# Three-layer cross network (CIN) in fp32: layer inputs kept in PSUM, 13 single split tiles a block instead of 12 in pairs, low parts two groups later

**Trace summary.** The page is one execution under the profiler, slowest core; times in us unless marked ns, Lnnn a source line. Parts: engine busy times, 40 slices in busy tenths (PEclk is TensorE's granted clock), DMA queues, the critical chain, the costliest instruction groups (busy, mean ns, idle before and its releaser), DMA issues.

```text
span 704.8 us, 6635 instructions
## 1 busy us (share of the span) xinstructions
PE 675.2 (96%) x2012; PEld 363.2 (52%) x2012; DVE 596.2 (85%) x351; ACT 205.9 (29%) x230; POOL 218.5 (31%) x143
## 2 busy tenths in 40 slices
PE   6788989999999999999999999999999999899997
PEld 5743444555455545555455545555555545354455
DVE  7667759998899889989999989988999997987581
ACT  1133133322242224222432225313322243123221
POOL 6378860068888100088688000000000000000000
PEclk9898999999999999999999999999999999999999
DMA  7699967996599539974799449962998269900000
GB/s 206 174 229 231 237 207 168 233 220 173 138 230 234 177 98 236 234 216 133 156 232 234 148 132 234 236 195 82 226 233 257 76 161 234 237 17 1 0 0 2
DMA packets 50501, 120.99 MB, mean 172 GB/s; under 512 B 11346, under 2 KB 22956, under 8 KB 50373
## 3 DMA queue, kind: packets, MB, share of 16 engines
q1 hardware_dynamic: 42951, 115.88, 66.0%
q10 hardware_dynamic: 3212, 3.77, 1.7%
q0 software_dynamic: 4320, 1.11, 1.6%
HBM read 118.17 MB, written 4.91 MB: 175 GB/s over the span
## 4 chain that ended last, share of the span: by engine, by line
PE 81%; DMA 11%; SPq 3%; DVE 3%; issue 1%; ACT 0%; DVEq 0%; ACTq 0%
PE banks L999 75%; DMA x0b<-x_dram 6%; DMA x0rep<-in_tbl_dram 2%; DMA x_dram<-turned 2%; DVE prod L896 2%; DMA x0rep<-x_dram 2%; PE banks L1086 1%; PE banks L951 1%; SPq L462 1%; PE banks L1080 1%; SPq L409 1%; PE banks L1079 1%; PE banks L956 1%; DVE low L852 1%; SPq L455 0%
## 5 line engine op out<-in xcount | busy, mean ns | idle before, releaser
L999 PE MATMUL banks<-prod,w_whole 128*128 128x512 f32 (+1 forms) x1056 | 472.3, 599 | 6.5 <-DVE prod L896 6.5
L896 DVE TENSOR_TENSOR prod<-x0rep,xk 128x2048 f32<-128x2048 f32 (+1 forms) x161 | 360.1, 2274 | 30.8 <-ACT xk L659 14.6
L999 PEld LDWEIGHTS banks<-prod,w_whole 128*128 128x128 f32 (+1 forms) x1056 | 201.4, 192 | 235.1 <-issue 225.7
L557 POOL DMA_INDIRECT emb<-in_tbl_dram,ids_sb x135 | 217.6, 1612 | 168.1 <-PE banks L956 114.0
L695 ACT ACTIVATE high<-prod 128x2048 fp32r<-128x2048 f32 x48 | 91.7, 1910 | 220.0 <-DVE prod L896 134.3
L852 DVE TENSOR_TENSOR low<-prod,high 128x2048 fp32r<-128x2048 f32 x48 | 109.9, 2289 | 29.1 <-ACT high L695 29.0
L999 PE MATMUL banks<-high,w_high 128*128 128x512 f32 x192 | 76.9, 481 | 0.0
L659 ACT ACTIVATE xk<-banks,bias 64x512 f32<-64x512 f32 x64 | 43.7, 683 | 91.5 <-PE banks L999 91.0
L896 DVE TENSOR_TENSOR prod<-x0b,x0a 117x2048 f32<-117x2048 f32 (+1 forms) x28 | 56.6, 2022 | 9.5 <-DMA x0b<-x_dram 9.5
L999 PE MATMUL banks<-high,w_low 128*128 128x512 f32 x192 | 59.6, 392 | 0.0
L999 PE MATMUL banks<-low,w_high 128*128 128x512 f32 x192 | 52.2, 394 | 7.2 <-DVE low L852 7.2
(11 more groups left out here) (78 smaller groups left out, 185.8 us busy)
## 6 DMA issues: line engine op xcount, KB each, us to landing
x0rep<-x_dram SPq DMA_DIRECT2D x312, 256.0 KB, 9.6
x0b<-x_dram SPq DMA_DIRECT2D x49, 468.0 KB
x0a<-x_dram SPq DMA_DIRECT2D x7, 468.0 KB
emb<-in_tbl_dram,ids_sb POOLq DMA_INDIRECT x135
x_dram<-turned SPq DMA_DIRECT2D x12, 156.0 KB
w_whole<-in_L_rec_w_dram SPq DMA_DIRECT2D x4, 256.0 KB, 3.3
x0rep<-in_L_rec_w_dram SPq DMA_DIRECT2D x6, 128.0 KB, 3.4
w_cols<-in_L_rec_w_dram ACTq DMA_DIRECT2D x1, 760.5 KB
```

Of the source, the lines that this page charges most:

```text
L557: pool.indirect_dma_start(emb[:, f, :], None, tables[f], bass.IndirectOffsetOnAxis(ap=column(f), axis=0)).then_inc(s_gather, 16)
L896: dve.tensor_tensor(dst, in0, in1, ALU.mult).then_inc(s_prod, 1)
L999: mm = pe.matmul(z[l][:, cols], weights, data[:, cols], start=start, stop=stop)
```

**Starting point.**

| | before |
|---|---|
| median of 3 runs | 704.98 us |
| the profiled execution, its own time | 706.57 us |
| its span in the profile | 704.8 us |
| TensorE (PE) busy | 675.2 us, 96% |
| VectorE (DVE) busy | 596.2 us, 85% |
| ScalarE (ACT) busy | 205.9 us, 29% |
| GpSimd (POOL) busy | 218.5 us, 31% |
| TensorE / VectorE busy from 240 to 320 us | 80.0 / 72.7 us |
| TensorE / VectorE busy from 480 to 560 us | 80.0 / 75.2 us |
| VectorE idle, waiting for highs of ScalarE | 29.0 us |
| VectorE idle, waiting for xk | 14.6 us in 7 waits |
| sum of layers 0 and 1 (once a block), first and last of 8 | 109.1 and 645.9 us |

**Computes.**

```python
e = jnp.stack([tbl_0[ids[:, 0]], ..., tbl_38[ids[:, 38]]], axis=1)   # 512 x 39 x 16
x0 = xk = e
for idx, (W, b) in enumerate([(w0, b0), (w1, b1), (w2, b2)]):
    z = jax.nn.relu(jnp.einsum('bhd,bkd,hks->bsd', x0, xk, W) + b[None, :, None])
    if idx != 2:
        xk = z[:, :64, :]            # the next layer's input
        direct.append(z[:, 64:, :])
    else:
        direct.append(z)
z = jnp.sum(jnp.concatenate(direct, axis=1), axis=-1)                # 512 x 256
h = jnp.concatenate([z, dense_ctx], axis=1)
h = jnp.maximum(h @ W_top1 + b_top1, 0.0)
h = jnp.maximum(h @ W_top2 + b_top2, 0.0)
y = h @ W_top3
```

**Patch.**

- xk is no longer copied to SBUF. ScalarE writes the 64 maps that go on, after the ReLU, into both halves of z in PSUM, and VectorE reads them there. It first does the direct maps (two ReLUs), then the doubled half (two), then the half in place (two).
- Before TensorE overwrites z0 for the next block, VectorE must have made the last products of layer 1.
- Split are now single tiles, at most one of a group: 6 in layer 1 and 7 in layer 2. Highs lie in a ring of 2 and lows in a ring of 3 single tiles.
- VectorE makes the low part of a group after the product two groups on (before: one group on), and TensorE adds it after the group two groups on (before: at once).
- 27 transposes without use at the start in place of 56; GpSimd issues its gathers in another loop (no tile is given to it for low parts).

```diff
-SPLIT = {0: (), 1: ((4, 5), (10, 11), (14, 15)), 2: ((4, 5), (10, 11), (14, 15))}
+SPLIT = {0: {},
+         1: {1: "dve", 3: "dve", 5: "dve", 9: "dve", 11: "dve", 13: "dve"},
+         2: {1: "dve", 3: "dve", 5: "dve", 7: "dve", 9: "dve", 11: "dve", 13: "dve"}}
+H_RING, L_RING = 2, 3
+LOW_LAG, PASS_LAG = 2, 2
-IDLE_TURNS = 56
+IDLE_TURNS = 27
...
 (ScalarE, evacuate: for each of the two banks c)
-                        relu(xk[l + 1][maps, :], maps, c)
-                        mm = relu(xk[l + 1][rest, :], maps, c)
+                    if c == 0 and (not isinstance(b, int) or b):
+                        act.wait_ge(s_sum01, b)
+                    relu(direct01[rest if l == 0 else maps, :], rest, c).then_inc(s_read[l], 1)
                 if l == 2:
                     return
+                for c in range(CH):
+                    act.wait_ge(s_read[l], b * CH + c + 1)
+                    relu(z[l][rest, :], maps, c).then_inc(s_doubled[l], 1)
+                for c in range(CH):
+                    act.wait_ge(s_doubled[l], b * CH + c + 1)
+                    mm = relu(z[l][maps, :], maps, c)
                 mm.then_inc(s_xk[l + 1], 1)
-                if not isinstance(b, int) or b:
-                    act.wait_ge(s_sum01, b)
-                for c in range(CH):
-                    mm = relu(direct01[rest if l == 0 else maps, :], rest, c)
-                mm.then_inc(s_read[l], 1)
...
 (ScalarE, highs)
+                    for k, t in enumerate(g.tiles):
+                        if split(l, t):
+                            act.wait_ge(s_prod, run.products(n))
+                            user = run.nth_back(split, n, k, H_RING)
+                            if user:
+                                act.wait_ge(s_high_pass, run.count(split, *user))
+                                ...
+                            act.activation(high[:, g.high_slot[k], :], prod[:, g.slot + k, :], ACT.Copy
                                            ).then_inc(s_high, 1)
...
 (VectorE)
-                        in1 = xk[l][:]
+                        in1 = z[l - 1]
...
-                    if (n or not run.prologue) and is_cut(run.same(n - 1)):
-                        low_part(run, n - 1)
+                    for m in range(lows_made, n - LOW_LAG + 1):
+                        low_part(run, m)
+                        lows_made = m + 1
...
 (TensorE, add: a group's whole tiles, then both passes over its high)
+                for k, t in enumerate(g.tiles):
+                    if split(l, t):
+                        pe.wait_ge(s_high, run.count(split, n, k))
+                        contract(l, w_high[:, w_at[l, t], :], high[:, g.high_slot[k], :], False, False)
+                        contract(l, w_low[:, w_at[l, t], :], high[:, g.high_slot[k], :], False, False
+                                 ).then_inc(s_high_pass, 1)
...
 (TensorE, groups)
-                        elif not isinstance(b, int) or b:
-                            pe.wait_ge(s_read[l], b)
+                        elif l == 0 and run.find(1, g.block - 1):
+                            pe.wait_ge(s_prod, run.products(run.find(1, g.block - 1)[-1]))
...
+                    last = g.tiles == GROUPS[l][-1]
+                    if last and l:
+                        for m in range(lows_added, n):
+                            add_lows(run, m)
+                        lows_added = n
+                    complete(run, n) if last else add(run, n)
+                    for m in range(lows_added, n - PASS_LAG + 1):
+                        add_lows(run, m)
+                        lows_added = m + 1
```

More of the change, by code:

```diff
@@ L110, in kind, with whole, split, stacked @@
             return "stack"
[L111 to L117, removed]
+        return "split" if t in SPLIT[l] else "whole"
+    def whole(l, t):
+        return kind(l, t) == "whole"
+    def split(l, t):
+        return kind(l, t) == "split"
+    def stacked(l, t):
+        return kind(l, t) == "stack"
+    def cut(l, t):
+        return not whole(l, t)
+    def pool_low(l, t):
+        return SPLIT[l].get(t) == "pool"
+    def dve_low(l, t):
+        return cut(l, t) and not pool_low(l, t)
     def layer(l, block):
@@ L130, in with_next, with n_tiles @@
         return one[:-1] + zero[:1] + one[-1:] + zero[1:AHEAD]
[L132 to L136, removed]
+    def n_tiles(groups, what):
+        return sum(what(g.layer, t) for g in groups for t in g.tiles)
     def apart(groups):
@@ L152, in cin_tower @@
             g.slot = 2 * (n + ahead) % P_RING
+        highs_before = lows_before = 0
+        if groups is prologue:
+            highs_before, lows_before = -n_tiles(prologue, split) % H_RING, -n_tiles(prologue, cut) % L_RING
+        for g in groups:
+            for k, t in enumerate(g.tiles):
+                if split(g.layer, t):
+                    g.high_slot[k] = highs_before % H_RING
+                    highs_before += 1
+                if cut(g.layer, t):
+                    g.low_slot[k] = lows_before % L_RING
+                    lows_before += 1
+        assert not n_tiles(groups[-max(LOW_LAG, PASS_LAG):], cut)
+    assert n_tiles(body, split) % H_RING == 0 and n_tiles(body, cut) % L_RING == 0
     class Run:
@@ L175, in products, with count, nth_back, last_user @@
             return self.g0 + n + 1
-        def tiles(self, n, k=0):
+        def count(self, what, n, k=None):
+            first = 0 if self.prologue else n_tiles(prologue, what) + self.body_no * n_tiles(body, what)
+            g = self.same(n)
+            rest = sum(what(g.layer, t) for t in g.tiles[len(g.tiles) if k is None else k + 1:])
             if n < 0:
[L180 to L187, removed]
+                return first - n_tiles(body[len(body) + n + 1:], what) - rest
+            return first + n_tiles(self.groups[:n + 1], what) - rest
+        def nth_back(self, what, n, k, steps):
+            for m in range(n, -1 if self.prologue else -len(pairs) - 1, -1):
+                g = self.same(m)
+                for i in reversed(range(len(g.tiles) if m < n else k)):
+                    steps -= what(g.layer, g.tiles[i])
+                    if steps == 0:
+                        return m, i
+            return None
+        def last_user(self, n, slot):
             for m in range(n - 1, -1 if self.prologue else -len(pairs) - 1, -1):
[L190 to L193, removed]
+                g = self.same(m)
+                if 0 <= slot - g.slot < len(g.tiles):
+                    return m, slot - g.slot
             return None
@@ L336, in cin_tower @@
         s_read = [sem(f"z{l}_evacuated") for l in range(3)]
+        s_doubled = [sem(f"z{l}_maps_doubled") for l in range(2)]
         s_sum01 = sem("direct01_summed")
@@ L352, in cin_tower @@
         MLP_BANKS = [spare[q % 2] for q in range(MLP_STEPS)]
-        LAST_BANKS = [z[m // 2][:, m % 2 * BANK:(m % 2 + 1) * BANK] for m in range(H1 // P)] + spare
-        LAST_BANKS.append(LAST_BANKS[0])
+        LAST_BANKS = [z[0][:, 0:BANK], z[0][:, BANK:], *spare, z[1][:, 0:BANK], z[1][:, BANK:], z[0][:, 0:BANK]]
         assert H1 // P == 4 and H2 // P == 2
@@ L392, in raw, with steps @@
             src, at = (w_cut, cut_at[l, t]) if (l, t) in cut_at else (w_whole, w_at[l, t])
+            if src is w_cut and at >= N_CUT:
+                src, at = w_cut_more, at - N_CUT
             return src[0:rows, at, :] if n is None else src[0:rows, at:at + n, :]
[L395 to L400, removed]
+        def steps(l):
+            found = []
+            for what in (whole, split):
+                tiles = [t for t in range(F * MAPS // P) if what(l, t)]
+                while tiles:
+                    by = tiles[1] - tiles[0] if len(tiles) > 1 else 1
+                    n = 1
+                    while (n < len(tiles) and tiles[n] - tiles[n - 1] == by
+                           and not (split(l, tiles[n]) and cut_at[l, tiles[n]] == N_CUT)):
+                        n += 1
+                    found.append((tiles[0], n, by))
+                    tiles = tiles[n:]
+            return found
+        N_WRAW = sum(len(steps(l)) + 1 for l in (1, 2))
         N_HIGH, N_LOW = n_of["split"] + 2 * n_of["stack"], n_of["split"] + n_of["stack"]
@@ L551, in _, with gather @@
             pool.wait_ge(s_ids, 16)
[L553 to L556, removed]
+            def gather(t, fields):
+                for f in fields:
                     pool.indirect_dma_start(
                         emb[:, f, :], None, tables[f],
[L559 to L564, removed]
+                        bass.IndirectOffsetOnAxis(ap=ids_sb[:, t, f:f + 1], axis=0)).then_inc(s_gather, 16)
@@ new lines, in lows_of @@
+            def lows_of(run, n):
+                g = run.groups[n]
+                for k, t in enumerate(g.tiles):
+                    if pool_low(g.layer, t):
+                        user = run.nth_back(cut, n, k, L_RING)
+                        if user:
```

(114 more changed lines are left out.)

47 lines of the change are left out of this document (26 added, 21 removed).

**After the run.** The edit cost 0.53% of the run time.

| | before | after |
|---|---|---|
| median, 14 runs each | 705.20 us | 708.86 us (706.99 to 713.37) |
| ratio | | 1.0053 (95%: 1.0037 to 1.0070) |
| span of the profiled execution | 704.8 us | 709.1 us |
| VectorE busy | 596.2 us | 606.2 us |
| VectorE idle, waiting for highs / for xk | 29.0 / 14.6 us | 8.0 / 33.4 us |

The account below looks back on a forecast made before the run. TensorE was taken to bound the kernel where the change acts: 705 - 2.9 (split tiles) - 3 (transposes) + 11 (idle) = 710 us, taken as 709 since some idle falls on existing waits; range 699 to 719 us.

Parts of the forecast that it names:

- TensorE bounds the loop, and one more split tile saves it 0.36 us a block.: In each block, a split tile costs TensorE 1.37 us against 1.73 us whole; one more saves 2.9 us in all.
- Of 3 us to spare at the first product of layer 2 one is left.: At layer 2's start, the product was ready at 339.4 us, needed at 342.4 us; xk comes 2 us later.
- TensorE idles 2.2 us in a block without transposes and 0.6 us in one with them, 11 us in all.: Over groups of one whole and one split tile, VectorE needs 3.35 us against TensorE's 3.1 us; adds 11 us.
- Of the 29 transposes left out, 3 us stay.: At the start, dropping 29 of 56 transposes frees up to 3.9 us; 3 kept, since that stretch later waits for loads.

**Why the prediction was right about the loss, and where its steps missed.**

The main cause of the 3.7 us is that xk for layer 2 is ready 2 us later, because all but one of the ReLUs now come after the last matmul of layer 1, in a kernel where VectorE, once its lead over TensorE is gone, is the slower of the two: over groups of one whole and one split tile its products start 3.33 us apart, and TensorE needs 3.11 us a group. VectorE also has a sum of 1.9 us to make right behind the first product of layer 2. With that xk written to SBUF in the old order, and all else as changed, the kernel took 703.17 us against 708.86 us, and the six blocks of the loop 460.1 us against 468.1 us. It takes both: the same delay put into the kernel before costs 4.5 us over those six blocks, and with VectorE relieved of 2.7 us of sums a block, with xk as late as ever, the time was 702.79 us.

- *TensorE bounds the loop, and one more split tile saves it 0.36 us a block.* About right for TensorE's work: a block without transposes of gathered rows has 75.5 us of it by its timeline (77.7 us less 2.2 us of gaps) against a period of 75.7 us before, so 0.2 us. But none of it reached the time: with xk early again such a block took 75.9 us, as one gap of 0.58 us stayed in it, before the first high of layer 1.
- *Of 3 us to spare at the first product of layer 2 one is left.* It is 1.2 us: the product is ready at 342.5 us, and TensorE reaches it at 343.7 us.
- *TensorE idles 2.2 us in a block without transposes and 0.6 us in one with them, 11 us in all.* The first is right in size, 2.2 us. The second was too small: one such block, read in the same way, has 1.3 us of gaps. From one sum of layers 0 and 1 to the next, the time grew by 2.0 us without transposes and by 0.7 us in two of the three blocks with them; the first of those grew by 1.4 us. So the six blocks lost 8.85 us, where the prediction's terms for them come to 3 x 2.2 + 3 x 0.6 - 6 x 0.36 = 6.2 us. The make-up of the 2.2 us was not all foreseen either: only about 1 us of it is a late product. The rest is late highs, 0.57 us of it because ScalarE takes out layer 2's z ahead of the first high of layer 1, which now belongs to the first group; this is the gap that stayed with the early xk.
- *Of the 29 transposes left out, 3 us stay.* This step failed. The first whole tile did start 3.1 us sooner than before (35.49 against 38.58 us), but with the 56 transposes put back the first sum of layers 0 and 1 stood at the same 108.07 us, since VectorE waits before it for the last of the loads of x0b. At that sum the term measures 0; the medians with 56 and with 27 transposes are 709.86 and 708.86 us, and the intervals of their ratios to before overlap. The start was 1.0 us shorter than before for another reason, which stays open.
- *Not in the prediction:* the sum of layers 0 and 1 comes once in each of the 8 blocks, and the stretch from the seventh to the eighth became 3.3 us shorter. In the kernel before, VectorE waits there 3.6 us for TensorE with a product, the low part comes behind that product, and TensorE waits 3.3 us for the low part (600.7 to 604.0 us); after, neither wait is there. The wait stayed when only the delay of xk was put into the kernel before (78.3 us for the stretch). It stayed away with the changed kernel's xk early (72.5 us), with low parts one group later instead of two (74.3 us) and with ten split tiles (74.0 us). So neither the order of the ReLUs nor the lag of two nor the number of split tiles took it away; which other part of the rewrite did, or why only this block had it, stays open.

So the predicted 709.0 us and the measured 708.86 us agree partly by luck. The six blocks lost 2.6 us more than the prediction's terms have for them, and the start and the end together gave 4.5 us, where it has 3 us from the start and about 1 us of loss in the two other blocks.

VectorE's durations agree with a page. The Trainium skill ("VectorE: DVE Perf Modes", the section on the TRN2 errata) gives (N + 151)/0.96 ns for an fp32 `tensor_tensor` of N elements, from which 1224 ns is an estimate for 1024; the trace has 1217 ns for a low part. In its section "Why PSUM operands drop a tier" the Trainium skill caps an fp32 instruction with a PSUM operand at 1x, the mode without speed-up. Here the product took 2283 ns from PSUM and 2287 ns from SBUF in one kernel, so the place of xk does not lengthen VectorE's products; what costs is that xk is late.

**What to carry to other kernels.**

An engine that feeds the bounding one has a lead, and the lead is what a later input spends: compare when the first product is ready with when it is needed, then follow both engines' durations over the next groups, since a feeder that is slower there pays out the rest of the delay. Before moving an intermediate into PSUM to be rewritten in place, count the evacuations that must now wait for the last matmul; here three more of them, 2 us a block, made 708.86 us of a kernel that takes 703.17 us without them. Work left out of one engine at the start earned nothing where another engine then waits for a load: look for the last wait ahead of the point that matters.

**What the runs showed that was not expected.**

- A smaller lag can cost far more than it saves: with one group instead of two between a product and its low part, the kernel took 721.06 us instead of 708.86, since VectorE then waits for ScalarE's highs, 12.4 us from 160 to 640 us, in place of ScalarE for VectorE, and TensorE's weight loads wait 24.1 us for products instead of 9.7.
- Three split tiles fewer a block, 1.1 us more work for TensorE, changed the time from 708.86 to 709.64 us only. Over six blocks TensorE took over 6.6 us of work and the time grew by 1.35 us: the relieved VectorE gave back 5.2 us of idle time, nearly all of it in the blocks without transposes, and at the start the first sum came 2.4 us sooner.
